# Attention stage of a decoder layer: the query stack built on GpSimd and turned by TensorE, one ring of four PSUM banks, denominators once a batch

## The edit

The query DMAs and the tiles `at_q_in` and `at_qT` are gone. GpSimd builds the query stack token-major in `at_qst` (a high copy, a second copy, and the low part by a subtraction), per half. TensorE turns it in four groups of four 128 x 128 transposes a half, and ScalarE (three groups) and VectorE (one) copy them, scaled, into `at_qs`. Scores and all turned tiles share a ring of four banks in a fixed order of 18 turns a step. The mask matmul of a score bank is now issued behind its score matmuls instead of ahead of them. Denominators, reciprocals and the broadcast are handled once a batch. The first and last steps are unrolled a little further. The diff, without semaphore names, unchanged calls and the code removed from functions shown above:

```diff
-        q_in = s.sb("at_q_in", [P, TPB, D])
-        qT = [s.sb(f"at_qT_{p}", [P, REP, S], F32R) for p in ("hi", "lo")]
+        qst = [s.sb(f"at_qst{i}", [P, TPB, REP, UN, 64], F32R) for i in range(2)]
...
-        den = s.sb("at_den", [P, 32])
-        rec = s.sb("at_rec", [P, 32])
+        den = s.sb("at_den", [P, 64])
+        rec = s.sb("at_rec", [P, 64])
         recb = s.sb("at_recb", [P, TPB, D])
         st = [s.ps(f"at_st{i}", [P, REP, P]) for i in range(3)]
-        sc = [s.ps(f"at_sc{i}", [P, D]) for i in range(3)]
+        ring = [s.ps(f"at_ring{i}", [P, D]) for i in range(4)]
         pv = s.ps("at_pv", [P, D])
-        tb = s.ps("at_tb", [P, 512])
...
+        TURNS = ("s0", "s1", "m", "qa", "s2", "s3", "s4", "s5", "qb", "qc", "s6", "s7", "s8", "s9", "qd", "k", "s10", "s11")
+        QUERIES = {"qa": (0, 0), "qb": (0, 2), "qc": (1, 0), "qd": (1, 2)}
+
+        def bank(e, name):
+
+            return ring[(2 * e + TURNS.index(name)) % 4]
...
             def step(j, w, q, e):
                 h = 2 * j + e
-                if e == 0 and within(j + 1, 0, B):
-                    load_q(j + 1)
-                if within(h + 1, 0, HALVES):
-                    load_stack(j + e, 1 - e, (2 * q + e + 1) % 4, PIECES * (h - 2) if within(h, 3, HALVES) else None)
-                if within(h - 4, 0, HALVES):
-                    wait_apart(sp, sm["den_turned"], h - 4 + 1, passed_sp)
-                    wait_apart(sp, sm["recb_loaded"], 16 * (h - 4), passed_sp)
-                    sp.dma_start(o_rec.rearrange("j (a b) -> (j a) b", b=32), rec[:]).then_inc(sm["rec_stored"], 16)
+                if e == 0 and within(j - 3, 0, B):
+                    wait_apart(sp, sm["den_turned"], j - 3 + 1, passed_sp)
+                    wait_apart(sp, sm["recb_loaded"], 16 * (j - 3), passed_sp)
+                    sp.dma_start(o_rec.rearrange("j (a b) -> (j a) b", b=64), rec[:]).then_inc(sm["rec_stored"], 16)
+                if e == 1 and within(j - 2, 0, B):
+                    b = j - 2
+                    for i in range(2):
+                        wait_apart(sp, raw_moved[i], 80 * b + 80, passed_sp)
+                    sp.dma_start(den[:], o_den[q].rearrange("j (a b) -> (j a) b", b=64)).then_inc(sm["den_loaded"], 16)
                 if within(h - 1, 0, HALVES):
                     wait_apart(sp, sm["m_kept"], h, passed_sp)
                     i = (2 * q + e - 1) % 4
                     for r in range(2):
                         sp.dma_start(f32(qs[i][64 * r + 48:64 * r + 49, :, :, :]).rearrange("p g h n -> p (g h n)"),
                                      f32(mT[i % 2][16 * r:16 * r + 16, :])).then_inc(m_loaded[i], 16)
+                if e == 0 and within(j - 3, 0, B):
+                    b = j - 3
+                    wait_apart(sp, sm["rec_stored"], 16 * b + 16, passed_sp)
+                    wait_apart(sp, sm["attn_done"], b, passed_sp)
+                    sp.dma_start(recb[:].rearrange("p u n -> p (u n)"),
+                                 o_rec.unsqueeze(1).to_broadcast([G, HD, TPB * D])).then_inc(sm["recb_loaded"], 16)
                 if within(h - 3, 0, HALVES):
                     i, b, x = 1 - e, j - 2 + e, raw[1 - e]
                     wait_apart(sp, sm["sums_kept"], 2 * (h - 3) + 2, passed_sp)
-                    sp.dma_start(o_den[i], x[HD:P:32, :, :].rearrange("p u n -> p (u n)")).then_inc(raw_moved[i], 16)
+                    sp.dma_start(o_den[(q + e) % 2, UN * i:UN * i + UN], x[HD:P:32, :, :].rearrange("p u n -> p (u n)"))\
+                        .then_inc(raw_moved[i], 16)
...
+            steps(sp, lambda: None, step)
...
+            def stack_q(h, e, b):
+                wait_apart(pool, sm["q_turned"], 4 * h - 4, passed_pool)
+                q = t["act"][:, bass.ds(TPB * b, TPB), :].rearrange("p u (h g d) -> p (u h) g d", h=REP, g=G)
+                q = q[:, :, UN * e:UN * e + UN, :]
+                x = qst[e][:].rearrange("p u h g c -> p (u h) g c")
+                pool.tensor_copy(x[:, :, :, 0:HD], q).then_inc(sm["q_hi"], 1)
+                pool.tensor_copy(x[:, :, :, HD:2 * HD], q).then_inc(sm["q_hi"], 1)
+                wait_apart(pool, sm["q_hi"], 2 * h + 1, passed_pool)
+                pool.tensor_tensor(x[:, :, :, 2 * HD:3 * HD], q, f32(x[:, :, :, 0:HD]),
+                                   ALU.subtract).then_inc(sm["q_stacked"], 1)
+
...
+                for x in qst:
+                    pool.memset(f32(x[:, :, :, :, 48:64]), 0.0).then_inc(sm["filled"], 1)
...
-                pool.wait_ge(sm["filled"], ONE + 3)
+                pool.wait_ge(sm["filled"], ONE + 5)
                 stack_k(0)
+                for e in range(2):
+                    stack_q(e, e, 0)
...
                     mask(PIECES * (h - 2), (3 * e) % 2)
-                if e == 0 and within(j - 3, 0, B):
+                if within(h + 2, 0, HALVES):
+                    stack_q(h + 2, e, j + 1)
+                if e == 1 and within(j - 3, 0, B):
                     b = j - 3
                     for r in range(2):
                         pool.wait_ge(raw_moved[r], ONE + 80 * b + 80)
-                    pool.wait_ge(sm["recb_loaded"], ONE + 32 * b + 32)
+                    pool.wait_ge(sm["recb_loaded"], ONE + 16 * b + 16)
...
-            def q_hi(b, rd, stacks_read):
-                act.wait_ge(sm["q_turned"], ONE + 2 * b + rd + 1)
-                if rd == 0:
-                    for x, n in stacks_read:
-                        wait(act, x, n)
-                act.activation(qT[0][:, 2 * rd:2 * rd + 2, :].rearrange("p h n -> p (h n)"), tb[:], ACT.Copy,
-                               scale=HD ** -0.5).then_inc(sm["q_hi"], 1)
+            def keep_q(h, i, name, x, n):
+                act.wait_ge(sm["q_turned"], ONE + 4 * h + 1 + sorted(QUERIES).index(name))
+                gh, c = QUERIES[name]
+                act.activation(qs[i][:, gh, c:c + 2, :].rearrange("p h n -> p (h n)"), x[:], ACT.Copy,
+                               scale=HD ** -0.5).then_inc(sm["q_act"], 1)
...
-                    if p == 1 and within(h - 1, 0, HALVES):
+                    if p == 0 and within(h - 1, 0, HALVES):
                         act.wait_ge(sm["m_turned"], ONE + h)
+                        act.activation(mT[(e - 1) % 2][:], bank(e, "m")[0:32, 0:P], ACT.Copy).then_inc(sm["m_kept"], 1)
...
-                    if e == 0 and p >= 4 and within(j + 1, 0, B):
-                        q_hi(j + 1, p - 4, [(q_loaded[(2 * q + k) % 4], 192 * w + 192) for k in range(2)])
+                    if p % 2 == 0 and within(h + 1, 0, HALVES):
+                        name = ("qa", "qb", "qd")[p // 2]
+                        keep_q(h + 1, (2 * q + e + 1) % 4, name, bank(e, name), p // 2)
...
-            def q_lo(b, rd):
-                dve.wait_ge(sm["q_hi"], ONE + 2 * b + rd + 1)
-                part = [x[:, 2 * rd:2 * rd + 2, :].rearrange("p h n -> p (h n)") for x in qT]
-                dve.scalar_tensor_tensor(part[1], tb[:], HD ** -0.5, f32(part[0]), ALU.mult, ALU.subtract)\
-                    .then_inc(sm["q_lo"], 1)
-
-            def keep_k(h, i):
+            def keep_q(h, i, x):
+                dve.wait_ge(sm["q_turned"], ONE + 4 * h + 3)
+                gh, c = QUERIES["qc"]
+                dve.tensor_scalar(qs[i][:, gh, c:c + 2, :].rearrange("p h n -> p (h n)"), x[:], HD ** -0.5, None,
+                                  ALU.mult).then_inc(sm["q_dve"], 1)
+
+            def keep_k(h, i, x):
                 dve.wait_ge(sm["k_turned"], ONE + h + 1)
-                dve.tensor_copy(ks[i][:].rearrange("p g n -> p (g n)"), tb[:]).then_inc(sm["k_kept"], 1)
+                dve.tensor_copy(ks[i][:].rearrange("p g n -> p (g n)"), x[:]).then_inc(sm["k_kept"], 1)
...
-                                              sc[n % 3][:].rearrange("p (h k) -> p h k", h=heads.stop - heads.start),
+                                              bank(e, f"s{n}")[:].rearrange("p (h k) -> p h k", h=heads.stop - heads.start),
                                               AX.X, ALU.max, negate=True).then_inc(sm["maxima"], 1)
-                    if p == 1 and within(h - 4, 0, HALVES):
-                        dve.wait_ge(sm["den_loaded"], ONE + 16 * (h - 4) + 16)
-                        wait_apart(dve, sm["rec_stored"], 16 * (h - 4), passed_dve)
+                    if p == 2 and within(h + 1, 0, HALVES):
+                        keep_q(h + 1, (2 * q + e + 1) % 4, bank(e, "qc"))
+                    if p == 4 and within(h + 1, 0, HALVES):
+                        keep_k(h + 1, (2 * q + e + 1) % 4, bank(e, "k"))
+                    if e == 1 and p == 5 and within(j - 2, 0, B):
+                        dve.wait_ge(sm["den_loaded"], ONE + 16 * (j - 2) + 16)
+                        wait_apart(dve, sm["rec_stored"], 16 * (j - 2), passed_dve)
                         dve.reciprocal(rec[:], den[:]).then_inc(sm["den_turned"], 1)
-                    if p == 3 and within(h + 1, 0, HALVES):
```

(96 more changed lines are left out.)

## What the kernel has to compute

```python
q = (x @ wq).reshape(b, s, N_HEADS, HEAD_DIM).transpose(0, 2, 1, 3)
k = (x @ wk).reshape(b, s, N_KV_HEADS, HEAD_DIM).transpose(0, 2, 1, 3)
v = (x @ wv).reshape(b, s, N_KV_HEADS, HEAD_DIM).transpose(0, 2, 1, 3)
q = _apply_rope(q, cos, sin)
k = _apply_rope(k, cos, sin)
k = jnp.repeat(k, rep, axis=1)
v = jnp.repeat(v, rep, axis=1)
scores = jnp.einsum('bhqd,bhkd->bhqk', q, k) / HEAD_DIM ** 0.5
scores = jnp.where(causal[None, None], scores, -jnp.inf)
probs = jax.nn.softmax(scores, axis=-1)
out = jnp.einsum('bhqk,bhkd->bhqd', probs, v)
return out.transpose(0, 2, 1, 3).reshape(b, s, DIM) @ wo
```

## The kernel as it stood

| what | value |
|---|---|
| median of three runs | 3280.7 us (3275.69 to 3285.8) |
| profiled execution, device time | 3280.95 us |
| its span | 3278.8 us |
| PE busy over the span | 2826.2 us, 86% |
| DVE, ACT, POOL busy | 1325.4, 860.3, 779.9 us |
| mean granted PE clock | 0.922 |

### Its profile

One profiled execution on the slowest core, in us unless ns is written; L12 is line 12 of the kernel. 1 busy time (PEld: TensorE's weight loads), 2 busy tenths in 40 slices (PEclk: granted clock), 3 DMA queues, 4 the chain that ended last, 5 costly groups with the idle time before them and its releaser, 6 DMA issues.

```text
span 3278.8 us, 46466 instructions
## 1 busy us (share of the span) xinstructions
PE 2826.2 (86%) x16154; PEld 2342.6 (71%) x16154; DVE 1325.4 (40%) x2276; ACT 860.3 (26%) x1573; POOL 779.9 (24%) x1110
## 2 busy tenths in 40 slices
PE   7968777773978777049999999999999999999998
PEld 6843333331756665039999999999999999999997
DVE  6745555551778888411321322322313313223211
ACT  2115444451144444111221211211212212112110
POOL 4523434441332232440110111011111101110110
PEclk9968888885988898569999999999999999999999
DMA  3125555542211221320320321212212203212110
GB/s 100 35 59 92 101 95 98 94 81 57 83 65 44 71 77 43 96 75 11 99 83 26 103 69 58 87 52 77 86 31 94 93 10 110 78 49 90 45 42 22
DMA packets 116217, 228.09 MB, mean 70 GB/s; under 512 B 33038, under 2 KB 34734, under 8 KB 115952
## 3 DMA queue, kind: packets, MB, share of 16 engines
q1 hardware_dynamic: 94272, 165.43, 19.8%
q0 software_dynamic: 21808, 60.65, 6.0%
HBM read 148.77 MB, written 38.94 MB: 57 GB/s over the span
## 4 chain that ended last, share of the span: by engine, by line
PE 55%; POOL 2%; issue 1%; DMA 0%; DVE 0%; DVEq 0%; ACT 0%; POOLq 0%
PE ex_hid L1727 28%; PE ex_acc L103 9%; PE ex_acc L102 9%; PE ex_acc L104 9%; POOL slot_table_dram L1550 2%; PE ex_xb L1697 1%; DMA ex_ys<-xn_dram,ex_rows_in 0%; POOL out_dram L1579 0%; DVE ex_ys L1640 0%; POOL ex_xg L1545 0%; POOL ex_ys L1560 0%; PE ex_acc L1697 0%; DVE ex_xT0l L1623 0%; DVEq L72 0%; ACT ex_xT0h L1590 0%
## 5 line engine op out<-in xcount | busy, mean ns | idle before, releaser
L1648 DVE SCALAR_TENSOR_TENSOR ex_h0l<-ex_hid,ex_h0h 128x640 fp32r<-128x640 f32 x128 | 105.6, 825 | 690.6 <-ACT ex_h0h L1607 690.6
L1648 DVE SCALAR_TENSOR_TENSOR ex_h1l<-ex_hid,ex_h1h 128x640 fp32r<-128x640 f32 x128 | 105.5, 824 | 613.7 <-ACT ex_h1h L1607 550.2
L596 DVE TENSOR_REDUCE at_nb<-at_sc 128x2 f32<-128x512 f32 (+1 forms) x384 | 245.7, 682 | 148.3 <-PE at_sc L659 147.1
L1607 ACT ACTIVATE ex_h0h<-ex_hid 128x640 fp32r<-128x640 f32 x128 | 90.2, 704 | 739.0 <-PE ex_hid L1727 732.5
L1607 ACT ACTIVATE ex_h1h<-ex_hid 128x640 fp32r<-128x640 f32 x128 | 90.2, 704 | 737.5 <-PE ex_hid L1727 701.1
L558 ACT ACTIVATE at_pT<-at_st 128x512 f32<-128x512 f32 x384 | 208.6, 597 | 261.7 <-PE at_st L671 260.3
L102 PE MATMUL ex_acc<-ex_w_h,ex_h1h 128*128 128x512 f32 x640 | 254.1, 397 | 0.0
L102 PE MATMUL ex_acc<-ex_w_h,ex_h0h 128*128 128x512 f32 x640 | 252.9, 395 | 0.0
L103 PE MATMUL ex_acc<-ex_w_l,ex_h0h 128*128 128x512 f32 x640 | 250.6, 392 | 0.0
L103 PE MATMUL ex_acc<-ex_w_l,ex_h1h 128*128 128x512 f32 x640 | 250.6, 392 | 0.0
L104 PE MATMUL ex_acc<-ex_w_h,ex_h1l 128*128 128x512 f32 x640 | 249.9, 390 | 0.0
(11 more groups left out here) (267 smaller groups left out, 5980.7 us busy)
## 6 DMA issues: line engine op xcount, KB each, us to landing
ex_raw<-in_w_tiles_dram SPq DMA_DIRECT2D x256, 256.0 KB
at_qs<-at_qT_hi SPq DMA_DIRECT2D x256, 64.0 KB, 2.8
x_in<-in_x_dram SPq DMA_DIRECT2D x32, 256.0 KB
at_q_in<-act SPq DMA_DIRECT2D x16, 512.0 KB
at_qs<-at_qT_lo SPq DMA_DIRECT2D x128, 64.0 KB, 2.6
act<-at_raw SPq DMA_DIRECT2D x128, 64.0 KB
at_recb<-o_rec_dram SPq DMA_DIRECT2D x32, 256.0 KB
op_x<-in_x_dram SPq DMA_DIRECT2D x32, 256.0 KB
```

The source lines that it names most:

```text
L596: dve.tensor_reduce(nb[e][:, r, p % 2, heads, qb], sc[n % 3][:].rearrange("p (h k) -> p h k", h=heads.stop - heads.start), AX.X, ALU.max, ...
L1607: act.activation(h[f % 2][0][:], hid[:, :, 0:HB], ACT.Relu).then_inc(sm["h_hi"], 1)
L1648: dve.scalar_tensor_tensor(h[f % 2][1][:], hid[:, :, 0:HB], 0.0, f32(h[f % 2][0][:]), ALU.max, ALU.subtract).then_inc(sm["h_lo"], 1)
```

## A guess before measuring

VectorE's wait at the reciprocal for the denominators' transfer was taken as the bound. Saving 1.6 us over about 34 halves, 54 us, plus about 8 us at the start made 62 us: 3219 us, range 3185 to 3265.

## On the chip

New time over old: 0.960, so faster.

The changed kernel took 3147.9 us (median of four, 3143.7 to 3153.6) where the kernel before took 3280.3 us in the same comparison: a ratio of 0.960, with a 95% interval of 0.958 to 0.962. The profiled execution after has a span of 3145.7 us, 133.1 us less than before.

A forecast was written before the change was run, and what follows sets the result against it.

The forecast's parts named there:

- The size of the old step: Attention stage: 2140 matmul instructions at 77 a half make 27.8 halves of 14.4 us, 11.1 busy and 3.3 idle.
- the prediction's own sum: TensorE, new half: 77 x 0.133 = 10.2 us, plus 2.0 of transposes, plus 0.6 of leftover waits, gives 12.8 us.
- The new step: Attention stage: a half batch takes 12.8 us, which saves 1.6 us over about 34 halves, 54 us.
- The price of an instruction: TensorE, two stretches at clock 0.93: 79.8 us on 601 instructions, 0.133 us each, taken for the new half.
- Leftover idle time: TensorE in the new half: an estimated 0.6 us of leftover waits.
- Which wait bounded the step: VectorE at the reciprocal: 32.4 us in 150 waiting for the denominators' transfer, 3.1 us a half, claimed as the bound.
- the query transfers go: DMA queue in the attention stage: the query transfers disappear, with no time given for it.
- The transposes: TensorE, attention stage: 12 more transposes a half, at 0.164 to 0.223 us each, add 2.0 to 2.7 us.
- The other engines: VectorE, ScalarE and GpSimd, with GpSimd's added work some 3.1 us, stay at 9 to 11 us a half, below TensorE.
- The way to the other side: Attention stage: TensorE's work 13.8 us plus 1.1 of waits, 14.9 a half, 17 us more, 3298 us; chance of slower 0.11.
- The start: Before the first scores: load, split and stacking transfers give way to about 8 us less, an estimate.

## Afterwards

### Why the prediction was right in its direction and wrong in its size

The kernel was forecast at 3219 us, 3185 to 3265. It took 3147.9 us: 132 us faster where 62 were forecast.

**The main cause.** The DMA queue held the attention step, and the query transfers had filled it. A step is half a batch. The queue issued 22.5 transfers a step, 12 of them for the query stack, at 0.66 us each with the gaps between them: 14.9 of the 16.57 us of a step were its own time, and 1.6 us it waited for what other engines and loads had to deliver first. The change leaves 8.5 issues, and TensorE, idle for 4.0 us a step before, is idle for 0.2. With the new query path and its ring of banks, and the denominators still once a half, the kernel took 3153.0 us, a step of 12.88 us. That is 123 us of the gain without the other part, measured against 3275.6 us on the same chip. With the denominators once a batch alone, which takes 1.5 issues out of the queue's step, it took 3204.7 us, 71 us of gain, and 14.50 us a step. The two do not add up, because either one relieves the same queue; the query part alone takes it off the path.

**The size of the old step.** This is the step of the prediction that failed. It counted 77 matmul instructions a half in the program, found 2140 in 400 us, and read 14.4 us a half. TensorE's trace holds each value product twice: the timeline shows 8 where the program issues a group of 4, so that a half has 89, and 400 us hold 24.0 halves of 16.6 us. The maxima are turned once a step, and the 31 intervals between these turnings give 16.57 us without any count. The saving a half was therefore 16.57 - 12.90 = 3.67 us, not 1.6. That is 2.1 us over 31 steps, 64 us, the most of the 70 that were missed.

The count is not all of it. With 89 in both places, the prediction's own sum would have been 89 x 0.133 + 2.0 + 0.6 = 14.4 us for the new half against 16.6 for the old one, a saving of 2.2 us over its 34 halves, 75 us, and 3198 us in all with its 8 us at the start. Most of the other 50 us lie in the new half, which the same sum makes 1.5 us too long.

**The new step.** 12.8 us was forecast and 12.90 measured, and that is luck: two errors cancel. The count was 12 short. The price of an instruction, taken at the granted clock of 0.93 as 0.133 us, came out at 0.126 us at a clock of 1.00, and at 0.123 without the query transposes. Leftover idle time was 0.2 us, not 0.6.

**Which wait bounded the step.** VectorE's wait at the reciprocal for the denominators' load was named as the bound. The wait was real: TensorE's own waits of 1 us or more for the maxima came to 67.6 us over the 31 steps, and with the denominators once a batch alone none was left. But it was one wait in a loop through a queue that was nearly full, and not what held the step by itself. When that load was issued ahead of the broadcast, it landed in 1.6 us instead of 5.9 and the wait fell from 102.9 to 45.2 us over the stage, yet the kernel became slower, 3316.3 us against 3275.6. TensorE waited for the query load instead, 89.0 us against 8.5. And the changed kernel with the reciprocal put back in its old place lost no time in its steps. The prediction had the queue in one half sentence ("the query transfers go") and gave it no time.

**Bytes or issues.** Twelve transfers of 64 KB a step to DRAM, read by nobody and put back into the changed kernel, left it at 3149.5 us, with a DMA share of 0.60. Twelve of 64 bytes to SBUF, which occupy the queue for 7.5 us a step instead of 5.5, gave 3170.2 us and a step of 13.48 us, with no wait of the queue left. So the moved bytes cost nothing here, and the number of issues does: 20.5 a step fill 13.48 us, and the 22.5 of the kernel before filled 14.9. Of the 3.7 us that the old step was longer, about 2.0 are issue time and about 1.6 the queue's waits.

**The transposes.** They were put at 2.0 us more a step. The 16 of a step cost 16 x 0.140 = 2.2 us where 4 on average had cost 0.9, 1.3 us more. A step's work on TensorE stayed at 12.6 to 12.7 us all the same: with its idle time down from 4.0 to 0.2 us a step, the granted clock rose from 0.86, a mixture of its levels of 1.2 and 2.4 GHz, to 1.00, and paid for them. The Trainium skill (TensorE: Matmul & The Clock Gate, Part 4: PE-mode transpose) gives about 390 ns for one 128 x 128 transpose in bf16 alone and about 275 ns for one in a kernel. The ones here are fp32, and the trace agrees with the second figure: 273 ns a piece at a clock of 1.00, overlapped to 0.140 us.

**The other engines.** GpSimd's stack took 2.5 us a step (forecast 3.1) and ScalarE's copies 0.61 us each. No other engine than TensorE holds the new step, as forecast: VectorE, ScalarE and GpSimd were busy 142, 138 and 143 us of 200.

**The way to the other side**, a kernel slower than before because the clock stays near 0.85 and the ring of four banks leaves 1.1 us of waits a half, did not happen. The clock was 1.00, and TensorE idled 0.2 us a step. The worry about the ring had ground: with three banks in it instead of four the step is 13.91 us and the kernel 3182.9 us, so the fourth bank is worth about 35 us of the result.

**The start.** About 8 us less before the first scores was forecast; the first maxima came at 193.8 us instead of 201.1, 7.3 earlier. Behind the steps another 6.9 us went that the forecast did not have.

**What stays open.** The new query path was not run with the old banks (three for scores, one for turned tiles), so the 123 us are not divided between the two. An estimate bounds the banks alone: as long as the queue had its 22.5 issues to make, its own time of 14.9 us a step left them at most 1.6 of the 3.7 us. Whether the place of the mask matmul matters was not tried, nor were 12 transfers of 64 KB from SBUF to SBUF that nobody reads.

### What to carry to other kernels

Look at the issuing queue's own timeline before naming a wait on a transfer as the bound: count its issues in a step, and take its waits off the step. If it hardly pauses (here 1.6 of 16.57 us) and its loads feed the engines whose results it later sends, the step is held by a loop through the queue, and shortening one wait in it can move the wait elsewhere (here to a slower kernel). Taking a whole class of issues out of the queue opened the loop here, even at the price of more transposes on the busiest engine. And take the length of a repeated step from a tile written once in each step, not from a count of instructions.

### What the runs showed of the hardware that I had not expected

- The time that the queue spends on one issue did not follow the bytes: 64 bytes to SBUF took 7.47 / 12 = 0.62 us, 64 KB from SBUF to DRAM 5.50 / 12 = 0.46 us, and the 64 KB query transfers from SBUF to SBUF about 0.61 us. With the gaps between issues a full queue took 0.66 us for one.
- A load of 16 KB issued right behind a broadcast of 256 KB landed after 5.9 us (median); ahead of it, after 1.6 us.
- Twelve more transfers of 64 KB a step, with the DMA share going from 0.23 to 0.60, slowed no engine: TensorE was busy for 49.3 of the 50 us from 350 to 400 in both.
